# Loading whole aggregated rows in one piece per partition in two node stages of a four-layer graph network

### What is the reference?

```python
x = _layernorm(x + _L0_gnn_ref(x, edge_attr_16, edge_attr_4, ..., edge_index), axis=-1)
x = _layernorm(x + _L1_gnn_ref(x, node_vec1, src, dst, edge_attr_4, edge_attr_64, ...), axis=-1)
x = _layernorm(x + _L2_gnn_ref(x, node_vec1, src, dst, edge_attr_4, edge_attr_10, ...), axis=-1)
x = _layernorm(x + _L3_gnn_ref(x, edge_attr_3, edge_attr_64, ..., edge_index), axis=-1)
...
# end of layer 2: aggregated messages s0..s3 (160 columns after the linear maps), a self-interaction si0, si1
out0 = si0 + 0.5 * o0
out1 = si1 + 0.5 * o1
return jnp.concatenate([out0, out1.reshape(N, 3 * MUL1)], axis=1)
...
# end of layer 0: out = node + aggregate; so the new row is layernorm(2 * x + aggregate)
out = node + jnp.concatenate([agg_s @ Wps, jnp.einsum('ncx,cd->ndx', agg_v, Wpv).reshape(n, CV * 3)], axis=-1)
```

### What was edited?

In the node stages of layers 0 and 2 the load of the aggregate takes all 192 columns of each row, as layers 1 and 3 do already. Columns 160 to 191 are then loaded and not read.

```diff
@@ -1585,12 +1585,11 @@
             xv = X_OF[L].rearrange("(p g q) c -> g p q c", g=NG, q=Q)
             tv = TABLE[L].rearrange("(p g q) c -> g p q c", g=NG, q=Q)
             ov = X_TO[L].rearrange("(p g q) c -> g p q c", g=NG, q=Q)
-            gw = MW[L] if L else C
             width = XW if L < 3 else C
 
             def load(i, v):
                 sp.dma_start(XI[:, v, :, :], xv[i * DEPTH + v]).then_inc(node_in[v % BUFS], 16)
-                sp.dma_start(GN[:, v, :, 0:gw], tv[i * DEPTH + v][:, :, 0:gw]).then_inc(node_in[v % BUFS], 16)
+                sp.dma_start(GN[:, v, :, :], tv[i * DEPTH + v]).then_inc(node_in[v % BUFS], 16)
```

### Where does the old version spend its time?

The page is one execution under the profiler, slowest core; times in us unless marked ns, Lnnn a source line. Parts: engine busy times, 40 slices in busy tenths (PEclk is TensorE's granted clock), DMA queues, the critical chain, the costliest instruction groups (busy, mean ns, idle before and its releaser), DMA issues.

```text
span 6106.2 us, 104002 instructions
## 1 busy us (share of the span) xinstructions
PE 4533.0 (74%) x25080; PEld 3497.3 (57%) x25080; DVE 4255.9 (70%) x12496; ACT 2593.6 (42%) x6202; POOL 4221.4 (69%) x6461
## 2 busy tenths in 40 slices
PE   7788647777777774007999877689987768888676
PEld 3577636666666663004666577556656755555676
DVE  8888748888888885555666599744437755555687
ACT  0355413333333332443334377544436743333576
POOL 1477646666666664886777588788867867777587
PEclk6999968888888886558999888799999889999888
DMA  9644421111111113992222277522228842222687
GB/s 419 209 110 110 91 33 40 39 38 39 39 39 37 39 39 93 279 277 67 61 63 60 75 246 254 177 72 72 70 79 264 267 133 71 71 71 67 206 267 225
DMA packets 662849, 749.14 MB, mean 123 GB/s; under 512 B 272149, under 2 KB 505843, under 8 KB 656104
## 3 DMA queue, kind: packets, MB, share of 16 engines
q1 hardware_dynamic: 563560, 583.00, 31.9%
q0 software_dynamic: 99200, 165.16, 9.8%
HBM read 454.36 MB, written 311.60 MB: 125 GB/s over the span
## 4 chain that ended last, share of the span: by engine, by line
POOL 31%; PE 24%; issue 23%; DVE 9%; DMA 5%; SPq 4%; ACT 3%; POOLq 1%; DVEq 0%; ACTq 0%
POOL sb_XG L807 6%; POOL sb_RS L1736 4%; POOL agg_dst L888 4%; PE ps_f L923 4%; POOL agg_src L888 3%; SPq L440 3%; DMA sb_GN<-agg_dst 2%; PE ps_o L1003 2%; PE ps_o L997 2%; PE ps_o L986 2%; POOL sb_DOT L817 2%; POOL sb_SQ L1726 2%; POOL sb_RST L845 2%; POOL sb_RS L1730 1%; PE ps_o L982 1%
## 5 line engine op out<-in xcount | busy, mean ns | idle before, releaser
L1689 ACT ACTIVATE sb_XI<-sb_XI,sb_NM,sb_RS 128x160 f32<-128x160 f32 x1600 | 701.6, 509 | 361.0 <-POOL sb_NM L1738 360.1
L1174 ACT COPY sb_M<-ps_o 128x192 f32<-128x192 f32 (+2 forms) x800 | 244.7, 306 | 860.6 <-PE ps_o L1003 857.6
L997 PEld LDWEIGHTS ps_o<-sb_MSG,sb_SEL 128*128 128x128 f32 x1600 | 307.3, 218 | 440.9 <-issue 440.9
L997 PE MATMUL ps_o<-sb_MSG,sb_SEL 128*128 128x192 f32 (+2 forms) x1600 | 452.5, 369 | 112.9 <-issue 96.3
L888 POOL DMA_INDIRECT agg_dst<-sb_M,sb_IDX x400 | 412.9, 1032 | 148.6 <-issue 131.8
L807 POOL DMA_INDIRECT sb_XG<-x_a,sb_A x400 | 415.8, 1040 | 131.3 <-issue 116.0
L1640 PE MATMUL ps_f<-sb_con,sb_XI 128*128 128x128 f32 x1200 | 214.4, 307 | 326.5 <-DMA sb_GN<-agg_dst 201.6
L1736 POOL TENSOR_TENSOR sb_RS<-sb_RS,sb_con 128x4 f32<-128x4 f32 x400 | 422.7, 1057 | 33.4
L1651 PE MATMUL ps_o<-sb_w,sb_NTa 128*128 128x160 f32 (+1 forms) x2400 | 434.7, 334 | 2.7 <-ACT sb_NTz L1677 2.7
L1003 PE MATMUL ps_o<-sb_M,sb_CAR 128*128 128x192 f32 (+2 forms) x1500 | 416.9, 362 | 17.6 <-ACT sb_M L1174 0.2
L1310 DVE TENSOR_TENSOR sb_P<-ps_f,sb_S 128x512 f32<-128x512 f32 x200 | 137.9, 690 | 417.0 <-PE ps_f L923 417.0
(11 more groups left out here) (252 smaller groups left out, 13782.2 us busy)
## 6 DMA issues: line engine op xcount, KB each, us to landing
x_a<-sb_XI SPq DMA_DIRECT2D x200, 328.0 KB, 2.5
sb_XI<-x_a SPq DMA_DIRECT2D x200, 328.0 KB, 3.3
sb_GN<-agg_dst SPq DMA_DIRECT2D x200, 320.0 KB, 4.0
agg_dst<-sb_zeros SPq DMA_DIRECT2D x25, 1536.0 KB
agg_src<-sb_zeros SPq DMA_DIRECT2D x25, 1536.0 KB
sb_GN<-agg_dst SPq DMA_DIRECT2D x100, 384.0 KB, 3.8
sb_GN<-agg_src SPq DMA_DIRECT2D x100, 384.0 KB, 3.8
sb_XI<-x_in SPq DMA_DIRECT2D x100, 328.0 KB, 3.6
```

Of the source, the lines that this page charges most:

```text
L997: pe.matmul(to, SEL[:, u, q, :], MSG[:, u, q, 0:MW[L]], start=True, stop=False, skip_group_check=True)
L1689: ins = act.activation(XI[:, v, q, 0:C], XI[:, v, q, 0:C], ACT.Identity, scale=RS[:, b, q:q + 1], bias=NM[:, b, q:q + 1])
```

### How fast was the old version?

| what | value |
|---|---|
| time, median of 3 (lowest to highest) | 6099.92 us (6098.67 to 6102.46) |
| the profiled execution's own time, and its span | 6107.98 us, 6106.2 us |
| busy share of the span: PE, DVE, ACT, POOL | 74%, 70%, 42%, 69% |
| mean granted clock of TensorE | 0.873 |
| 16 DMA engines: moved over the span | 749.14 MB, 123 GB/s on average |
| residual adds of layer 0's node stage, first to last start | 2407.2 to 2748.6 us |
| residual adds of layer 2's node stage, first to last start | 4573.9 to 4945.0 us |

### What happened to the run time?

The edit hardly moved the run time (+0.23%).

The changed kernel took 6114.01 us (median of 9 runs, 6110.46 to 6128.19) against 6102.46 us for the kernel before (9 runs, 6094.44 to 6108.76): a ratio of 1.0023 with an interval of 1.0013 to 1.0033. It is slower by a little, and clearly so. The profiled executions lie closer together than the medians (6107.98 and 6111.11 us), because the rest of the program differs by some microseconds from one execution to the next: outside the node stages of layers 0 and 2 (each counted from its first to its last residual add) the profiled execution took 5393.7 us before and 5387.8 us after.

The account below looks back on a forecast made before the run. The prediction took GpSimd to pace the node stages of layers 0 and 2, with the DMA engines close behind. Nothing removed and nothing added gave a sum of 0 and a forecast of 6099 us, no change, range 6082 to 6116 us.

Parts of the forecast that it names:

- GpSimd's 8.5 us: Layer 2's node stage: GpSimd waited for VectorE's statistics only 8.5 us in 200, taken as a sign that GpSimd paces it.
- GpSimd sets that pace: Node stages of layers 0 and 2: GpSimd, busy 3.08 us a group, paces groups of 3.57 and 3.70 us.
- So nobody gets data later: Aggregate's load: would land after 3.7 us as in layer 1, against 4.1 and 3.8 us in layers 0 and 2.
- The larger bytes and the better pieces nearly cancel: DMA in layers 0 and 2: a fifth more bytes, a quarter of the pieces, plus 0.07 to 0.08 us a group.
- Layer 0 pays nothing, as GpSimd paces it: Layer 0's node stage: chain of waits stays on GpSimd and issue between its steps, so nothing added to 3.57 us a group.
- The rival by which the DMA queue paces both stages: Layers 0 and 2: all 200 groups pay 0.07 us, 14 us in all, 6114 us; chance of slower 0.18.
- the sum of 0: Path that sets the end: nothing removed and nothing added, with some microseconds either way from where VectorE's work meets GpSimd's steps.

### Why was the prediction wrong?

The main cause first. In layer 2 ScalarE waits for the load of the group four ahead before it normalises the group two behind, and that load is issued only behind the store of the group four behind: landing, four activations and three issues go round once in two groups (7.74 us in the run with 192 columns in four pieces, whose chain hardly left this round). The 32 further columns make the load of layer 2 land after 4.2 us, where it landed after 3.8 us (4.19 and 3.93 us by the means over 300 us). A longer landing is paid once in two groups, as far as this round sets the pace: 0.4 us / 2 = 0.2 us a group at most, 0.13 us by the means, and less where GpSimd is the slower one, as it is in some stretches of layer 2 before the change. In the middle of layer 2 (20th to 80th store) a group went from 3.71 us (mean of three kernels that load 160 columns there) to 3.84 us (mean of three that load 192). The whole stage, from the first to the last residual add, went from 369.5 to 378.6 us (means of the same kernels): 9.1 of the 11.6 us between the medians. With the loads issued one group earlier, so that the landing goes round in three groups, the two widths took 3.40 and 3.41 us a group and 340.6 and 343.0 us for the stage, although the landings were longer still (4.3 and 4.7 us).

Layer 0 seems to pay most of the rest. Its stage took 340.6 to 342.0 us in the five profiled executions that load 160 columns there, and 343.4 to 344.1 us in four of the five that load 192. The fifth took 337.3 us, so these 2 us are likely but not settled.

The warning stood in the table of waits from which the prediction took GpSimd's 8.5 us. For the same 200 us of the kernel before it holds a row six times as large (who waits, for what: us in total, times, longest us), of ScalarE waiting for the load that the change makes longer:

```profile
ACT sb_XZ L1670 <- DMA sb_GN<-agg_dst: 51.7, 52, 2.7
```

Point by point:

- "GpSimd sets that pace" in both stages, so that nothing is added on the path that sets the end: right for layer 0, wrong for layer 2, and this is the step that failed. For layer 0 the prediction had read the chain of waits; for layer 2 it rested on one row of the table of waits, GpSimd's 8.5 us of waiting for VectorE in 200 us. A short wait of one engine doesn't say that this engine sets the pace. Over 300 us the chain of layer 2 puts 24.8% on the landing of that load before the change and 35.3% after it. And GpSimd could go faster: freed from the landing, layer 2 ran at 3.40 us a group, where it had run at 3.71.
- "So nobody gets data later": wrong. The prediction took the 3.7 us of layer 1's loads of the same size, but layer 1 ran at 4.17 us a group with its DMA engines 80% busy. In layer 2, at 86%, the same load landed after 4.2 us, and in layer 0, at 91%, after 4.6 us; in a layer 2 that another order of ScalarE's work had slowed to 4.28 us a group, at 77%, it landed after 3.9 us. A landing time holds for the load on the queue it was read under.
- The larger bytes and the better pieces nearly cancel, plus 0.07 to 0.08 us a group of DMA time: right in kind (0.85 x 200/52 = 3.27 us a group in layer 2 after the change, 3.26 us before it), and of no use for the end. With 160 columns in one piece the share in layer 2 fell from 0.88 to 0.82 and the kernel's time stayed (ratio 0.9996, 0.9987 to 1.0005); with 192 columns in four pieces it rose to 0.90 and the time was that of the change (1.0022, 1.0012 to 1.0031). The time followed the bytes, not the share.
- Layer 0 pays nothing, as GpSimd paces it: held within the noise of the kernel's time. With the whole rows in layer 0 alone the ratio was 1.0003 (0.9994 to 1.0012), and its groups took 3.59 us as before; the 2 us named above are below what the time can show.
- The rival by which the DMA queue paces both stages, 14 us and 6114 us: the number came out, the mechanism didn't, so that was luck. It put half of the price in each stage; layer 2 paid 9.1 us and layer 0 some 2. With the whole rows in layer 2 alone the ratio was already 1.0020 (1.0011 to 1.0029), and with the loads issued a group earlier the queue moved 308 GB/s in a stage where it had moved 275, and the stage was faster.
- The forecast of no change, 6099 us: the measured 6114.01 us lies inside the range of 6082 to 6116 us only because the range was wide; the sum of 0 had no term for the landing.

The Trainium skill, page "Perfetto Trace Analysis", section "DMA Optimizations", advises to batch small transfers into larger ones against an overhead for each, above all where a kernel is bound by DMA. Read for the pieces of one load, the busy share agrees (0.88 to 0.82 for the same bytes in a quarter of the pieces); the time stayed, since the share wasn't what set the end. Its section "Optimization Strategy" asks to find the gaps of the engine in question and the semaphore that ends them; in layer 2 before the change 77.3 us of ScalarE's gaps in 300 us were ended by this load, and 10.5 us by GpSimd.

What stays open: the two pairs in which layer 2's pace was equal still differ by 6.6 and 7.8 us in their medians (with ScalarE's order turned round, and with earlier loads), with ranges that overlap. If that is real, it isn't in the steady pace of layer 2, and the 2 us of layer 0 are too little for it. Nor does any run show why GpSimd's steps take 3.59 us a group in layer 0 and 3.40 us in layer 2.

### What carries over to other kernels?

In a pipeline of buffers, look for every place where an in-order engine waits for a load ahead of the work that lets a later load be issued, and count over how many groups that round goes: the landing, that work and the issues, divided by that number, are a floor of the pace, whatever the busy shares say. Read the chain of waits of each stage by itself before naming its pace, and take a landing time only from a stage with the same load on the queue. Where such a round is the pace, issuing loads a group earlier can be worth more than the shape of the transfer: here it gave 33 us on the kernel before, against 12 us lost by a fifth more bytes. Count the other rounds as well before such a move: turning ScalarE's order round freed the same landing and cost 42 us, because the way through TensorE, VectorE and GpSimd then closed in four groups of 4.27 us.

### What did the runs show of the hardware?

The landing grew by somewhat more than the bytes would suggest: 65,536 B more in a load took 0.4 us more in layer 2 and 0.5 us more in layer 0 by the medians over 200 us of each, and about 0.3 us in both by the means (3.93 to 4.19 us over 300 us of layer 2, 4.17 to 4.49 us over 260 us of layer 0). At the 268 GB/s that the queue moved in layer 2 before the change, those bytes alone are 65,536 B / 268 GB/s = 0.24 us. The Trainium skill, page "DMA: Bandwidth & Descriptors", section "Anatomy of one DMA — SWDGE (gpsimd) path", fits a DMA's time, for transfers that GpSimd issues, as about 2.0 us and the bytes over 436 GB/s; as an estimate by that, the addition would be 0.15 us, and this case measured 0.3 to 0.4 us in layer 2 for transfers issued by SyncE on a queue that is 85 to 88% busy. The other transfers of a group grew too, though their bytes didn't: in 300 us of layer 2 the row load went from 3.3 to 3.6 us to landing and the store from 2.3 to 2.6 us.
